# Experts with a shared expert: 24 buffers for gathered rows in place of 8, and two gathers behind each of the first scatters

**Profile.** How to read it: one execution, slowest core, us unless ns; L and a number is a source line. 1 busy time by engine, 2 the same in 40 slices (tenths; PEclk the granted TensorE clock), 3 DMA queues, 4 the chain that set the end, 5 groups by cost and what they waited for, 6 DMA issues and landing times. The chain is left out here.

```text
span 4002.9 us, 60331 instructions
## 1 busy us (share of the span) xinstructions
PE 3291.2 (82%) x19635; PEld 1996.3 (50%) x19635; DVE 2708.6 (68%) x7212; ACT 1828.9 (46%) x2668; POOL 1013.6 (25%) x1089
## 2 busy tenths in 40 slices
PE   4659999977576967999999869789767996997898
PEld 2422333344355852222222258668656774886687
DVE  8888888576776458999999564464566445544453
ACT  1225666665122531677777725323222333553454
POOL 3442430021334631000000036426501571000000
PEclk8869999998787976999999969889877998998899
DMA  1042331000021122000000031221201112000100
GB/s 48 1 140 76 113 113 38 2 1 1 22 86 46 47 72 88 19 18 19 26 19 11 22 147 47 75 88 45 83 1 70 36 52 102 0 0 1 53 0 21
DMA packets 88138, 185.24 MB, mean 46 GB/s; under 512 B 24560, under 2 KB 43056, under 8 KB 84784
## 3 DMA queue, kind: packets, MB, share of 16 engines
q1 hardware_dynamic: 60704, 116.03, 8.7%
q0 software_dynamic: 26576, 64.79, 5.4%
q10 hardware_dynamic: 576, 0.79, 0.1%
HBM read 119.92 MB, written 60.82 MB: 45 GB/s over the span
## 5 line engine op out<-in xcount | busy, mean ns | idle before, releaser
L2125 ACT ACTIVATE core_pr<-core_two 128x1024 f32<-128x1024 f32 (+3 forms) x896 | 794.3, 933 | 440.0 <-PE core_two L2087 439.2
L2151 DVE TENSOR_REDUCE core_mx<-core_one 128x1 f32<-128x512 f32 x1280 | 800.6, 682 | 21.6 <-PE core_one L2071 18.1
L2071 PE MATMUL core_one<-arena,core_q_sb 64*128 64x512 bf16 (+3 forms) x1792 | 548.8, 381 | 106.7 <-DMA core_q_sb<-core_q_sb 44.5
L2071 PEld LDWEIGHTS core_one<-arena,core_q_sb 64*128 64x128 bf16 x1792 | 140.7, 94 | 690.1 <-DVE core_mx L2151 525.5
L2098 PE MATMUL core_ps_o<-core_pr,core_vals 128*32 128x512 f32 (+3 forms) x3584 | 438.1, 561 | 1.6 <-ACT core_oT L2129 0.5
L2087 PE MATMUL core_two<-core_q_sb,arena 64*128 64x512 bf16 (+3 forms) x1792 | 362.2, 361 | 6.4 <-ACT core_pr L2125 5.4
L2148 DVE CUSTOM_DVE_ANT_0 core_junk<-core_one,behind 128x128 bf16<-128x128 f32 (+3 forms) x512 | 230.3, 486 | 59.3 <-PE core_one L2071 53.9
L2019 POOL COPY core_vals<-arena 128x288 f32<-128x288 f32 x32 | 14.5, 455 | 979.2 <-PE core_ps_o L2098 979.2
L340 POOL DMA_INDIRECT expert_out<-arena,moe_first_dest_index x142 | 139.9, 985 | 100.6 <-ACT arena L512 89.9
L340 POOL DMA_INDIRECT expert_out<-arena,moe_second_dest_index x142 | 139.9, 985 | 99.7 <-ACT arena L512 90.0
L336 POOL DMA_INDIRECT arena<-expert_rows,moe_first_row_index x142 | 137.4, 968 | 98.6 <-DVE moe_first_dest_index L614 55.9
(11 more groups left out here) (532 smaller groups left out, 7350.4 us busy)
## 6 DMA issues: line engine op xcount, KB each, us to landing
arena<-expert_out SPq DMA_DIRECT2D x64, 256.0 KB, 3.1
core_q_sb<-q_parts SPq DMA_DIRECT2D x384, 32.0 KB
arena<-k_parts SPq DMA_DIRECT2D x360, 32.0 KB
expert_rows<-arena SPq DMA_DIRECT2D x16, 512.0 KB, 11.6
core_w_raw<-in_m_up POOLq DMA_DIRECT2D x25, 256.0 KB, 4.0
m_hi<-core_w_hi POOLq DMA_DIRECT2D x25, 256.0 KB, 2.8
m_lo<-core_w_lo POOLq DMA_DIRECT2D x25, 256.0 KB, 3.3
q_parts<-qkv_parts SPq DMA_DIRECT2D x16, 384.0 KB, 2.6
```

The costliest lines, as they stand in the source:

```text
L2071: pe.matmul(one[bank][:, 0:width], q_sb[rows, hq, pair, qt * P:(qt + 1) * P], k_sb[rows, hq, pair, kc * CW:kc * CW + width], start=True, s ...
L2125: a.activation(pr[:, k % 2, hp, :, off:CW], two[hp][:, :, off:CW], ACT.Exp, scale=HD ** -0.5).then_inc(s_exp, 1)
L2151: v.tensor_reduce(mx[:, h * TPB + qt, kc:kc + 1], one[bank][:, 0:width], AX.X, ALU.max).then_inc(s_read, 1)
```

**Old kernel.**

- time, median of 3 runs: 4015.75 us (4010.53 to 4017.01)
- the profiled execution's own time: 4004.72 us
- its span: 4002.9 us
- mean granted clock of TensorE: 0.899
- PE, DVE, ACT, POOL busy, whole span: 82%, 68%, 46%, 25%
- a gather (L336) on POOL in `moe_second`, mean: 967 ns, x142
- a scatter (L340) on POOL in `moe_second`, mean: 985 ns, x142
- `moe2_first`, slots: first gather, last scatter: at 2671.97 us, 2879.99 us
- `moe2_second`, slots: first gather, last scatter: at 3109.63 us, 3317.55 us

**Task.**

```python
x = x + 0.5 * _L2_ffn_ref(_layernorm(x), shared_w1, shared_w2, experts_w1, experts_w2, gate_w)
x = x + _L2_attn_ref(_layernorm(x), W_qkv, W_out)
x = x + 0.5 * _L2_ffn_ref(_layernorm(x), shared_w1, shared_w2, experts_w1, experts_w2, gate_w)

def _L2_ffn_ref(x, ...):                       # 4096 tokens, 8 experts, hidden width 512
    shared = silu(x @ shared_w1.T) @ shared_w2.T
    top_k_gates, top_k_idx = top_k(x @ gate_w.T, 2)
    gates = zeros((T, 8)).at[arange(T)[:, None], top_k_idx].set(softmax(top_k_gates, axis=1))
    h = einsum('td,ehd->teh', x, experts_w1)
    expert_out = einsum('teh,edh->ted', silu(h), experts_w2)
    return shared + einsum('ted,te->td', expert_out, gates)
```

**Modification.** In the stages with a shared expert `xr` becomes a tensor of its own with 24 buffers, with one semaphore each. Six gathers are issued ahead in place of eight. Behind each scatter come up to two gathers in place of one, until gathering is 24 slots ahead of the scatter (from slot 18 on one each); the last gather, of slot 70, stands behind the scatter of slot 46. The stages with gated experts keep 8 buffers and their order. The number of gathers and scatters, and the four `y` buffers, stay.

```diff
-    R, YB = 8, 4
-    xr = room[:, 0:R * P].rearrange("p (r n) -> p r n", n=P)
+    R, YB = (8, 4) if gated else (24, 4)
+    FIRST, MORE = (8, 1) if gated else (6, 2)
+    xr = room[:, 0:R * P].rearrange("p (r n) -> p r n", n=P) if gated else st.sb("xr", [P, R, P])[:]
...
-    s_row, s_sc = g.s_row, g.s_scattered
-    rows0 = [g.sparse_runs * 16 * len(range(i, SLOTS, R)) for i in range(R)]
+    s_row, s_sc = g.s_row[R], g.s_scattered
+    rows0 = [g.sparse_runs % 2 * 16 * len(range(i, SLOTS, R)) for i in range(R)]
...
-            for s in range(R):
+            rest = iter(range(FIRST, SLOTS))
+            for s in range(FIRST):
                 gather(s)
             p.wait_ge(s_chain, DEST)
             for s in range(SLOTS):
                 scatter(s)
-                if s + R < SLOTS:
-                    gather(s + R)
+                for ahead in itertools.islice(rest, min(MORE, max(0, s + R + 1 - min(FIRST + MORE * s, s + R)))):
+                    gather(ahead)
...
-        g.s_row = [sem(f"row{i}") for i in range(8)]
+        g.s_row = {n: [sem(f"row{n}_{i}") for i in range(n)] for n in (8, 24)}
```

**Outcome.** The edit hardly moved the run time (-0.15%).

| | before | changed |
|---|---|---|
| time, median of 20 runs each | 4010.31 us | 4005.52 us |
| ratio, 95% interval | | 0.9985 (0.9979 to 0.9991) |
| span of the profiled execution | 4002.9 us | 4001.5 us |
| slots of `moe2_first`, first gather to last scatter | 208.0 us | 204.9 us |
| slots of `moe2_second`, first gather to last scatter | 207.9 us | 204.6 us |

The kernel became faster by 0.15%, or 6.0 us (3.6 to 8.4 us by the interval; 4010.31 x 0.0015); the two medians lie 4.8 us apart. The mechanism is the forecast one; each stage gained less than forecast.

What follows compares the result with a forecast made beforehand. TensorE bounds each shared-expert stage for 14 slots, then GpSimd at 2.57 us a slot, then TensorE at 2.14 once gathers end. A stage gains 4.4 us, two 9 us: 4007 us, range 3999 to 4014.

Steps and rivals of the forecast that it cites:

- The mechanism: Shared-expert stages: gathers of 1.24 us move into GpSimd's early idle time, 1.63 us a slot; each stage gains 4.4 us.
- the restart behind the last gather: After slot 47's scatter at 3271 us: slot 51's y at about 3274, down products of slots 52 and 53 end by 3277.
- The two other ways: Both stages: TensorE stays at 2.57 us a slot, 4028 us in all (slower: 0.06); or the full gain, 3988 us.
- The full 14 us a stage: Both shared-expert stages: 11 gathers of 1.24 us each leave the end if GpSimd alone sets it, making 3988 us.

**Why the prediction was right, and where a size was off.**

**What bounded the stage.** A slot is one tile of 128 rows: GpSimd issues the DMA that gathers its rows and, when TensorE's products are copied into a buffer `y`, the DMA that scatters them; a stage has 71 slots. The prediction said that in the first 14 slots of the two stages with a shared expert TensorE sets the pace and GpSimd idles 1.63 us a slot, and that from there on GpSimd does, with a scatter and a gather of 2.57 us a slot against TensorE's 2.14. The runs bear this out. In the first part 11 more gathers left the scatter of slot 13 where it was, 67.9 us after the first gather. For the second part, with 24 row buffers but the gathers in their old order the kernel took 4014.4 us against 4011.4, a ratio of 1.0006 (0.9995 to 1.0017), and with eight result buffers `y` beside that 4013.2 us. Buffers alone bring nothing while GpSimd's queue sets the pace.

**What moved.** By the scatter of slot 13 the change has issued 11 gathers more, in time that GpSimd spent idle. That part was free, as forecast.

**Why only a quarter of it reached the end.** 11 gathers of 1.24 us would be 14 us a stage; the slots became 3.2 and 3.3 us shorter. The prediction named the reason: gathers go on being doubled behind the scatters of slots 13 to 17, where GpSimd has no idle time, which delays every later scatter by 6 us, and TensorE can't use that time, as only four results fit into `y`. Both halves were shown. The scatter of slot 47 came 161.5 us after the first gather in place of 155.1. With the doubling stopped at slot 13 (19 row buffers in place of 24) the slots took 200.3 us in place of 204.6 and the kernel 3996.3 us (against 4011.4 before on that chip, ratio 0.9966, 0.9955 to 0.9978). With eight `y` buffers in place of four and all else as changed they took 196.1 us and the kernel 3986.2 us (ratio 0.994, 0.9923 to 0.9956). In the trace of the changed kernel the copy into `y` waits 32.2 us for landing scatters within 71 us, where it waited for none before.

**The main cause.** The change takes GpSimd's idle time at the start of the slots for gathers, so that the last gather comes 35 us earlier (160.2 us after the first in place of 194.9), but the end comes only 3.3 us earlier, as four `y` buffers keep TensorE within four slots of the scatters: GpSimd now idles 1.17 us a slot at the end instead. With eight `y` buffers the same order brings the end 11.8 us earlier than before the change (196.1 us in place of 207.9).

**The term that was mis-sized.** The prediction took a gain of 4.4 us in the slots of a stage, 8.8 us for both, and rounded it to 9; measured were 3.2 and 3.3. The term that the forecast had too small is the restart behind the last gather. The down product of slot 53 (the expert's second product) was to end 6 us after the start of the scatter of slot 47, and ended 6.8 us after it. The landing of that scatter wasn't the fault: the copy into `y` of slot 51, which needs it, started 2.6 us after the scatter had, where the forecast allowed 3. For such a landing the Trainium skill (DMA: Bandwidth & Descriptors, Anatomy of one DMA — SWDGE (gpsimd) path) has a fit of 2.0 us and the bytes at 436 GB/s, by which a scatter of 64 KB would land after 2.15 us, an estimate. The trace of before comes near it, with a median of 2.3.

From the start of that copy to the end of the down product of slot 53 the forecast allowed 3 us, and it took 4.25: the down product of slot 52 started 0.74 us after it, that of slot 53 another 2.45 us later, and it took 1.06. Even at the pace of 2.14 us this adds up to 3.94, so 0.9 us of the miss are in the forecast's own sum and 0.3 in a slower pace; the quicker copy gave 0.4 back. The 0.3 us stand between the turn of rows and the up product behind it, which started 1.7 us after the end of the late copy of slot 51; that the late copy caused them is argued from such distances and not tested. The further 15 slots took 32.3 us, 32.1 by the forecast.

**The time.** From `moe2_first` to the start of the block behind `moe2_second` the trace of the changed kernel is 7.7 us shorter: 6.5 in the slots, 0.6 between the slots of the two stages, and 0.7 in the loads and sums behind the last scatter, a stretch that took 25.7 to 26.8 us in the six traces. The forecast counted neither. The timed runs say 6.0 us, 3.6 to 8.4. The forecast was 9 us by its sum, taken from a first median of 4015.75 us of only three runs; with the 20 runs of before that came out at 4010.31. So it is in part luck that the measured 4005.5 us lie so close to the forecast 4007: the start was taken 5.4 us too high and the gain 4.2 us above the 4.8 between the medians, and the two offset each other. The larger chance, 0.50, went to a gain of over 0.2%, which did not come; the measured 0.15% had 0.44.

**The two other ways.** That TensorE would keep the pace of 2.57 us to the end and the stage lose its 6 us did not come: behind the last gather the scatters follow at 2.14 us (3277.98 to 3280.12 and on). The full 14 us a stage did not come either, for the reason above.

**What to carry to other kernels.**

When an in-order queue has idle time early and is the bottleneck later, move into the idle time exactly the work that fits: one more transfer behind each step while the queue idles, none once it doesn't. Count the next buffer in the chain as well: work done ahead is worth something at the end only if the unit that overtakes the queue has room for its results; here four more result buffers were worth 8.5 us in one stage and 7.0 in the other, and nothing before the queue was reordered. The profiled span of one execution hid most of a gain of 7.7 us here, as its clock stood lower behind the changed stretch; compare the stretch that was changed and not the whole.

**What the runs showed of the hardware that was not expected.**

The clock of TensorE rose at different points in the same code. In the first product block behind `moe2_second` the granted clock was still 0.50 for 10 us with the engine busy 6.87 us of them, in the changed kernel; in the kernel before it was 0.91 in the stretch of the same work, and 0.67 to 0.92 in the four others. Between the changed kernel and the one before it made 3.8 us of difference.

The landings of the scatters did not change with the order. The trace of the changed kernel gives no landing time for them, but the copies into `y` show it: the 23 copies of `moe2_second` that waited for the scatter of four slots earlier started 2.34 to 3.89 us after that scatter had started, with a median of 2.35. In the kernel before, the view of landings gives a median of 2.3 us.
